# Softmax steps of three units joined on VectorE, and the padding split and moved on GpSimd

**Profile.** How to read it: one execution, slowest core, us unless ns; L and a number is a source line. 1 busy time by engine, 2 the same in 40 slices (tenths; PEclk the granted TensorE clock), 3 DMA queues, 4 the chain that set the end, 5 groups by cost and what they waited for, 6 DMA issues and landing times. The chain is left out here.

```text
span 1056.1 us, 37484 instructions; the slowest of 8 cores (1046.8 to 1056.1 us)
## 1 busy us (share of the span) xinstructions
PE 914.1 (87%) x15696; PEld 714.5 (68%) x15696; DVE 836.4 (79%) x1800; ACT 729.7 (69%) x1467; POOL 691.6 (65%) x943
## 2 busy tenths in 40 slices
PE   1899999999989999899998999799998999796281
PEld 1677777877667777677776777677776777575241
DVE  3366665699877899689986999779986899788787
ACT  0576665678767888578775888578875788675442
POOL 0644444667675778677766777667776777775753
PEclk9999999999998999899998999899998999898586
DMA  7400003000300013000300003000000000000111
GB/s 196 131 3 2 3 2 94 3 14 23 118 26 16 26 40 105 18 16 27 117 27 16 18 26 118 19 24 27 26 26 16 18 27 27 18 25 25 44 44 70
DMA packets 18168, 42.77 MB, mean 40 GB/s; under 512 B 2896, under 2 KB 15440, under 8 KB 17104
## 3 DMA queue, kind: packets, MB, share of 16 engines
q1 hardware_dynamic: 16400, 39.00, 11.3%
q10 hardware_dynamic: 1600, 1.37, 0.6%
HBM read 20.64 MB, written 19.73 MB: 38 GB/s over the span
## 5 line engine op out<-in xcount | busy, mean ns | idle before, releaser
L894 POOL TENSOR_TENSOR yt<-yt,prod 128x448 f32<-128x448 f32 (+1 forms) x240 | 253.3, 1055 | 205.0 <-ACT prod L747 185.7
L1190 DVE SCALAR_TENSOR_TENSOR psC<-x1m,weff,psC 128x392 f32<-128x392 f32 (+1 forms) x434 | 273.0, 629 | 10.8 <-ACT psC L723 8.1
L865 POOL TENSOR_TENSOR sT<-sT,mx 128x392 f32<-128x392 f32 x192 | 160.3, 844 | 81.4 <-DVE mx L1078 78.4
L693 ACT ACTIVATE P<-sT 128x392 f32<-128x392 f32 x192 | 102.8, 536 | 124.6 <-POOL sT L865 124.4
L391 PE MATMUL psR<-xn,wm 128*128 128x400 f32 x384 | 172.3, 531 | 8.5 <-ACT nt L647 3.6
L872 POOL TENSOR_TENSOR P<-P,rc 128x392 f32<-128x392 f32 x192 | 160.7, 851 | 19.3 <-DVE rc L1092 19.3
L1071 DVE TENSOR_TENSOR sT<-psS,BM 128x392 f32<-128x392 f32 x192 | 107.4, 560 | 61.9 <-PE psS L412 59.4
L468 PE MATMUL psO<-PT,V 49*32 49x49 f32 x6144 | 110.1, 210 | 50.1 <-ACT PT L703 49.0
L468 PEld LDWEIGHTS psO<-PT,V 49*32 49x32 f32 x6144 | 83.0, 109 | 95.7 <-ACT PT L703 65.9
L747 ACT ACTIVATE prod<-x1t,weff 128x448 f32<-128x448 f32 (+1 forms) x240 | 139.1, 631 | 3.3 <-POOL yt L894 2.6
L391 PE MATMUL psR<-wm,xn 128*128 128x192 f32 x512 | 137.6, 351 | 0.4 <-ACT kt L675 0.4
(11 more groups left out here) (112 smaller groups left out, 1852.8 us busy)
## 6 DMA issues: line engine op xcount, KB each, us to landing
Xm<-in_x SPq DMA_DIRECT2D x7, 1568.0 KB, 8.5
out<-ym SPq DMA_DIRECT2D x55, 196.0 KB, 1.9
Xt<-in_x SPq DMA_DIRECT2D x16, 392.0 KB, 10.7
out<-yt SPq DMA_DIRECT2D x23, 224.0 KB, 2.1
Xm<-in_x SPq DMA_DIRECT2D x2, 784.0 KB, 11.4
out<-ym SPq DMA_DIRECT2D x7, 224.0 KB, 1.9
out<-yt SPq DMA_DIRECT2D x7, 140.0 KB, 1.8
out<-Xm SPq DMA_DIRECT2D x2, 224.0 KB, 2.2
```

Source lines behind the costliest of these rows:

```text
L865: TT(v, v, per_window(mx[:, u, :]), ALU.subtract).then_inc(centred, 1)
L894: TT(acc, acc, product(q, i), ALU.add).then_inc(conv_p, 1)
L1190: v_.scalar_tensor_tensor(out=out, in0=v, scalar=weff[:, n % 2, 0, tap:tap + 1], in1=acc, op0=ALU.mult, op1=ALU.add).then_inc(conv_m, 1)
```

**Starting point.**

| | before |
|---|---|
| time, median of 3 runs | 1059.71 us (1057.87 to 1079.25) |
| profiled execution, time and span of its slowest core | 1058.13 us, 1056.1 us |
| PE busy | 914.1 us, 87% |
| DVE busy | 836.4 us, 79% |
| ACT busy | 729.7 us, 69% |
| POOL busy | 691.6 us, 65% |
| ACT exponential waiting for POOL centring | 124.4 us, 93 times, longest 6.3 us |
| POOL tail sums waiting for ACT products | 185.7 us, 58 times |
| PE attention times V waiting for ACT | 49.0 us, 25 times, longest 5.3 us |

**Task.**

```
x = x + swin(gn(x))     # x: 64 x 56 x 56 x 192, f32; gn: 32 groups
                        # swin: windows of 7x7 shifted by 3, 6 heads of 32 channels:
                        #   softmax(q k' + bias + mask) v, then a projection with bias
x = x + dwconv(gn(x))   # depthwise 3x3, zero padding, plus bias
```

**Change tried.** VectorE's bias add, maxima, sums and reciprocals each cover all three units in one operation, so their semaphores count 1 per strip. The padding is written 13 slots behind instead of 12, in two pieces. On ScalarE and GpSimd the exponentials, products, tail sums and scaling have other places in the slot.

```diff
 # TensorE
-                pe.wait_ge(biased, upto(3, g - 1, 3))
+                pe.wait_ge(biased, upto(1, g - 1, 1))
...
-                pe.wait_ge(biased, upto(3, g + 1, u + 1))
+                pe.wait_ge(biased, upto(1, g + 1, 1))
 # ScalarE, slot
                     normalise(*m, 1)
-                if live(*s):
-                    exponentials(*s, 0)
-                if live(*m):
                     split(*m)
+                if tail:
+                    products(*c, c[1] % 2 * 2 + 0)
                 if live(*b):
                     evacuate_qk(*b, 0)
                 if live(*o):
                     evacuate_pt(*o, 0)
                 if live(*s):
-                    exponentials(*s, 1)
+                    exponentials(*s, 0)
                 if live(*b):
                     evacuate_qk(*b, 1)
+                if live(*s):
+                    exponentials(*s, 1)
                 if live(*o):
                     evacuate_pt(*o, 1)
...
                 if tail:
-                    products(*c, c[1] % 2 * 2 + 0)
+                    products(*c, c[1] % 2 * 2 + 1)
                 if live(*b):
                     evacuate_v(*b, 0)
...
                 if live(*b):
                     evacuate_v(*b, 1)
-                if tail:
-                    products(*c, c[1] % 2 * 2 + 1)
 # GpSimd
-            def pads(n):
+            def pads(n, part):
...
+                R, C = MAIN_ROWS, TAIL_ROWS
+                if part:
+                    return rows(n, R, C, fill, fixes, copy)   # the eight row fills and copies, as before
+                after(1, n, 11)
+                pool.wait_ge(resid, upto(4, gidx(n, STRIPS - 1), 4))
+                copy(x1main(n, 1, R - 2, 1, 3), x1main(n, 1, R - 2, 57, 3)).then_inc(fixed, 1)
...
+                fixes(4)
 # GpSimd, slot
                 if live(*s):
                     centre(*s, 0)
                     centre(*s, 1)
-                if streamed(*c1, 2 * TAIL_DRAIN):
-                    add_products(*c1, c1[1] % 2 * 2 + 1)
-                if live(*s):
                     centre(*s, 2)
-                    normalise(*s, 0)
                 if tail:
                     add_products(*c, c[1] % 2 * 2 + 0)
+                if closes(*e3):
+                    pads(e3[0], 0)
                 if live(*s):
+                    normalise(*s, 0)
                     normalise(*s, 1)
                     normalise(*s, 2)
...
                 if closes(*e2):
                     conv_weights(e2[0])
-                    pads(e2[0])
+                if closes(*e3):
+                    pads(e3[0], 1)
+                if tail:
+                    add_products(*c, c[1] % 2 * 2 + 1)
 # VectorE
-            def add_bias(n, r, u):
+            def add_bias(n, r):
                 g = gidx(n, r)
-                dve.wait_ge(s_done, upto(3, g, u + 1))
+                dve.wait_ge(s_done, upto(3, g, 3))
+                dve.wait_ge(centred, upto(3, g - 1, 3))
+                dve.wait_ge(exped, upto(3, g - 1, 3))
...
-                v_.tensor_tensor(sT[:, u, :], psS[:, u, 0:TOK], BM[:, int(r == STRIPS - 1), u, :],
+                v_.tensor_tensor(sT[:, :, :], psS[:, :, 0:TOK], BM[:, int(r == STRIPS - 1), :, :],
                                  ALU.add).then_inc(biased, 1)
...
+                dve.wait_ge(exped, upto(3, g, 3))
+                src = P[:, r % 2, :].rearrange("p (s j) -> p s j", j=64)[:, :, 0:L]
+                v_.reduce_sum(sm[:, :, :].rearrange("p u w -> p (u w)"), src, AX.X).then_inc(summed, 1)
 # VectorE, slot after
                 if live(*s):
                     add_bias(*s)
                     maxima(*s)
                 if live(*e):
                     residual(*e, 0)
                     residual(*e, 1)
                 if c == (IMAGES - 1, 0):
                     tail_diagonals()
                 if conv:
                     convolve(*c, 1)
                     convolve(*c, 2)
                     convolve(*c, 3)
                 if live(*e):
                     x1_statistics(*e)
                 if closes(*e):
                     norm_gather(1, e[0])
                 if conv:
                     convolve(*c, 4)
                 if live(*s):
                     sums(*s)
                 if conv:
                     convolve(*c, 5)
                 if live(*s):
                     reciprocals(*s)
                 if conv:
                     convolve(*c, 6)
```

More of the change, by code:

```diff
@@ L861, in centre @@
                 g = gidx(n, r)
-                pool.wait_ge(maxed, upto(3, g, u + 1))
+                pool.wait_ge(maxed, upto(1, g, 1))
                 v = sT[:, u, :].rearrange("p (w j) -> p w j", j=L)
@@ L868, in normalise @@
                 g = gidx(n, r)
-                pool.wait_ge(recip, upto(3, g, u + 1))
+                pool.wait_ge(recip, upto(1, g, 1))
                 v = P[:, r % 2, u * WIN * 64:(u + 1) * WIN * 64].rearrange("p (w j) -> p w j", j=64)[:, :, 0:L]
@@ L940, in conv_weights, with rows @@
                 TT(b2[:, p, :], bpc[:, :], mw[:, :], ALU.add).then_inc(gn[1], 1)
-            def pads(n):
[L944 to L963, removed]
+            def rows(n, R, C, fill, fixes, copy):
                 fill(x1main(n, 54, 1, 0, XW), 1, XW, 0)
@@ L978, in pads, with fill, fixes @@
                 fixes(12)
+            def pads(n, part):
+                copy = nc.gpsimd.tensor_copy
+                def fill(dst, rows, cols, tl, p0=0):
+                    z = zeros[p0:128, 0:rows * cols].rearrange("p (r c) -> p r c", c=cols)
+                    v = mfill[p0:128, tl:tl + 1].unsqueeze(2).to_broadcast([128 - p0, rows, cols])
+                    TT(dst, z, v, ALU.subtract).then_inc(fixed, 1)
+                def fixes(done):
+                    pool.wait_ge(fixed, upto(FIX, n, done, IMAGES - 1))
+                R, C = MAIN_ROWS, TAIL_ROWS
[4 more added lines that the diff above has]
+                copy(x1main(n, 1, R - 2, 1, 3), x1main(n, 1, R - 2, 57, 3)).then_inc(fixed, 1)
+                copy(x1tail(n, 0, 128, 1, C - 2, 1, 3), x1tail(n, 0, 128, 1, C - 2, 57, 3)).then_inc(fixed, 1)
+                fixes(1)
+                fill(x1main(n, 0, R, 0, XW)[:, :, 0:58:57], R, 2, 0)
+                fixes(2)
+                fill(x1tail(n, 0, 128, 0, C, 0, XW)[:, :, 0:58:57], C, 2, 1)
+                fixes(4)
             def slot(n, r):
                 s, m, c = stage(n, r, LAG_SCORES), stage(n, r, LAG_NORM), stage(n, r, LAG_TAIL)
-                c1 = stage(n, r, LAG_TAIL + 1)
                 a1, a2 = stage(n, r, LAG_STATS + 1), stage(n, r, LAG_STATS + 2)
-                e1, e2 = stage(n, r, LAG_PROJ + 1), stage(n, r, LAG_PROJ + 2)
+                e1, e2, e3 = (stage(n, r, LAG_PROJ + k) for k in (1, 2, 3))
                 tail = streamed(*c, 2 * TAIL_DRAIN)
@@ L1062, in x_statistics, with maxima, sums, reciprocals @@
                 v_.bn_stats(st1[:, 0, r, :], xmain(n, r)).then_inc(x_stats, 1 if r < STRIPS // 2 else 2)
-            def add_bias(n, r, u):
+            def add_bias(n, r):
                 g = gidx(n, r)
-                dve.wait_ge(s_done, upto(3, g, u + 1))
+                dve.wait_ge(s_done, upto(3, g, 3))
+                dve.wait_ge(centred, upto(3, g - 1, 3))
+                dve.wait_ge(exped, upto(3, g - 1, 3))
                 if g == 0:
                     dve.wait_ge(bias_table, 1)
-                v_.tensor_tensor(sT[:, u, :], psS[:, u, 0:TOK], BM[:, int(r == STRIPS - 1), u, :],
+                v_.tensor_tensor(sT[:, :, :], psS[:, :, 0:TOK], BM[:, int(r == STRIPS - 1), :, :],
                                  ALU.add).then_inc(biased, 1)
-            def maxima(n, r, u):
+            def maxima(n, r):
                 g = gidx(n, r)
-                dve.wait_ge(biased, upto(3, g, u + 1))
-                v_.reduce_max(mx[:, u, :], sT[:, u, :].rearrange("p (w j) -> p w j", j=L), AX.X).then_inc(maxed, 1)
-            def sums(n, r, u):
+                dve.wait_ge(biased, upto(1, g, 1))
+                v_.reduce_max(mx[:, :, :].rearrange("p u w -> p (u w)"), sT[:, :, :].rearrange("p u (w j) -> p (u w) j", j=L),
+                              AX.X).then_inc(maxed, 1)
+            def sums(n, r):
                 g = gidx(n, r)
[L1083 to L1087, removed]
+                dve.wait_ge(exped, upto(3, g, 3))
+                src = P[:, r % 2, :].rearrange("p (s j) -> p s j", j=64)[:, :, 0:L]
+                v_.reduce_sum(sm[:, :, :].rearrange("p u w -> p (u w)"), src, AX.X).then_inc(summed, 1)
+            def reciprocals(n, r):
                 g = gidx(n, r)
-                dve.wait_ge(summed, upto(3, g, u + 1))
-                dve.wait_ge(probs, upto(3, g - 1, u + 1))
-                v_.reciprocal(rc[:, u, :], sm[:, u, :]).then_inc(recip, 1)
+                dve.wait_ge(summed, upto(1, g, 1))
+                dve.wait_ge(probs, upto(3, g - 1, 3))
+                v_.reciprocal(rc[:, :, :], sm[:, :, :]).then_inc(recip, 1)
             def o_lows(n, r):
@@ L1202, in slot @@
```

(15 more changed lines are left out.)

**Estimate beforehand.** TensorE was taken to set the pace in ordinary slots, with GpSimd's padding starving it once per image. Gains of 38 + 12 less 4 made 46 us, forecasting 1013 us, range 993 to 1033.

**After the run.** The kernel now needs 3.1% less time.

The changed kernel took 1025.88 us (median, 1024.22 to 1026.94), 0.969 of the time before (95% interval 0.966 to 0.971). The profiled execution took 1025.67 us with a span of 1023.9 us, against 1058.13 and 1056.1 us. Runs in which one die was slowed are left out of every ratio and move no median given here by more than 1 us.

The account below looks back on a forecast made before the run.

Parts of the forecast that it names:

- VectorE's joined operations: On VectorE, three operations becoming one: earlier partial outputs may save 0.2 us in each of 64 slots, 12 us.
- What comes back from the padding: In the padding slot, of ScalarE's 6.26 us idle about 4.3 return, plus 1.2 of clock: 38 us over seven images.
- The reordered tail: Products ahead of Q's evacuation and the later padding at the end were to cost about 4 us.
- The way to the other side: Early products delay Q's evacuation 1 us every slot, stall moves one slot on: 64 us lost, about 1078; slower chance 0.03.

**Why the prediction was right in direction and too large in size.**

**The main cause.** The kernel became 33 us faster because the new lists of ScalarE and GpSimd won far more than the padding's new place lost. ScalarE now evacuates Q and the first transposed probabilities ahead of the first exponential, so a late centring starves TensorE much less. With the joined operations and the padding in its old slot, the kernel took 1102.4 us under the old lists and 1005.7 under the new ones, 97 us less and 52 less than the kernel before (1057.6 beside it); the padding's move as it was made then gave 20 back, to 1025.9. The place of the first two exponentials is shown to be needed: put back alone it gave 1181.1 us, slower than the kernel before. The other parts made alone to the kernel before gained nothing: VectorE's joined operations and new order gave 1102.4 us and the padding's move 1062.5, with 1058.5 for the kernel before beside them. The new lists alone on the kernel before were not tried, nor GpSimd's list or the early products apart from the exponentials, so what each of these brings stays open.

**The bottleneck was named rightly for the padding, and in part for ordinary slots.** The prediction said that TensorE sets the pace in ordinary slots and that, once per image, GpSimd's padding holds the centring, the exponential and with them TensorE back. The slot that held it took 22.5 to 23.2 us in images 2 to 6 (counted from 0) and takes 13.5 now, and over six images 55 us went. But in the very stretch of an ordinary slot that it quoted VectorE was busier than TensorE, 13.07 of 13.40 us against 12.79, and in some slots VectorE sets the pace, as said below.

**What comes back from the padding: the step that failed.** The prediction took the 6.26 us that ScalarE sat idle, let the first convolution tap wait until about 2 us into the next slot, added 1.2 us for the clock, and so counted 5.5 us of net gain in each of seven images, 38 us. Both sides of this balance were mis-sized. What was to be won is TensorE's loss, not ScalarE's idle time. In the kernel before TensorE idled 5.3 us in such a slot of images 2 to 6 and lost another 3.7 to 4.4 to work at the lower clock. In image 4 the slot took 23.20 us with TensorE busy 17.94, where one without the stall takes 13.5:

```profile
549.49:572.69 23.20, 17.94 (x252) 14.52 (x249) 13.45 (x29) 11.36 (x25) 15.41 (x33) 0.78 0.03 12
559.68 0.88 PE L468 MATMUL psO<-PT,V 49*32 49x49 f32 x32 [5.26 <-ACT PT L703]
```

What is given back is larger too. In the changed kernel the second piece ended 2.5 us into the next slot, much as forecast, but ScalarE, whose list had become shorter at its end, had been free since 435.97 us and waited 3.94 us for it. Behind the tap came, among others, 1.8 us of early products and then Q; TensorE idled 3.19 us and lost another 3.2 at half clock. The slot took 19.9 instead of 13.5 us. So in images 2 to 6 about 3.0 us came back, 2.1 of idle time and 0.9 of clock, where the prediction had 4.3 and 1.2. And only six images had the stall before, while seven have the new one: 55 us won less 44 given back is 11, not 38. With the second padding piece written directly behind the first, and nothing else changed, the kernel took 984.5 us: the tap's wait alone was worth 41 us. With the whole padding back in its old slot it took 1005.7 us. So under the new lists the move a slot later loses 20 us as it was made, and gains 21 with both pieces early in that slot.

**VectorE's joined operations: the size right, the way to it not.** The prediction gave them 12 us, 0.2 in each slot by earlier partial outputs, and held that VectorE is not the limit. Split into three again at the same places, the kernel took 1037.4 us, 11.5 us more, and the projection waited 24.2 us for VectorE instead of 13.9. But in the profiles that came from three of an image's eight slots, 0.5 to 0.7 us in each. In one of them VectorE was busy 13.3 of 13.8 us with the units apart and 12.7 of 13.1 joined, with TensorE busy 12.7 in both, so VectorE was the limit there. Most slots that TensorE fills (13.5 us) kept their length. The gain holds only under the new lists: VectorE's part alone on the kernel before cost 44 us (1102.4 against 1058.5). With it the exponentials' wait for the centring grew from 124.4 to 185.1 us, since a maximum over three units ends later than the first unit's did and the first exponential stood in front of work that TensorE needed. GpSimd's scaling also waited 209.0 us for the reciprocals instead of 19.3; how much each of the two cost was not separated. The prediction had priced VectorE's part as if the lists did not matter to it. The operation itself went from three of 560 ns to one of 1383. The Trainium skill's page "VectorE: DVE Perf Modes", in its section on the TRN2 errata, gives (N + 151) / 0.96 ns for an fp32 two-input add, an estimate of 1382 ns for 1176 elements; the trace agrees.

**The reordered tail was priced with the wrong sign.** The prediction took 4 us off for early products and later padding. Instead the slots in which the next image's norm is due fell from 14.9 to 13.1 us, 12 us in all. With the units apart they took 13.8 us, so about 4 of the 12 belong to the joined operations and 8 to the lists. In the kernel before GpSimd came to that norm behind tail sums that had waited for ScalarE's late products, and ScalarE then waited for the norm:

```profile
583.86 2.42 POOL L894 TENSOR_TENSOR yt<-yt,prod 128x448 f32<-128x448 f32 x2 [3.83 <-ACT prod L747]
590.29 0.72 ACT L641 ACTIVATE xn<-Xm,nb,rs 128x392 f32<-128x392 f32 x1 [2.73 <-POOL nb L921]
```

Now the products come earlier and half of the tail sums behind the norm, and ScalarE's wait for it went from 17.8 us to 2.7 in all. No run moved these alone. With both padding pieces early the slots took 13.1 us as well, though ScalarE waited 9.9 us for the norms, so that wait is not the whole of it.

**The way to the other side.** The prediction said that early products could hold Q's evacuation back in every slot and that the stall could only move one slot on. The first half did not occur in ordinary slots: most took 12.6 to 13.5 us, and ScalarE waited for TensorE's Q (65.6 us in 45 times) instead of coming late to it. In the long slot it did, for 1.8 us. The second half came true in part: a stall of 6.4 us, where the forecast had counted a wait of 2.

**What to carry to other kernels.**

The list of an engine that works in order, as ScalarE does here, is a queue: put what the bottleneck engine waits for ahead of anything that may itself have to wait, and only then join operations upstream, since a joined operation hands over its first part later. When side work is moved to a later place, find its first consumer and see where that stands in its own engine's list; here the consumer was the first entry of the next slot. Price a stall by the idle time of the engine that sets the pace, not of the one that holds it up, and for TensorE add the time at half clock that may follow, even when the idle time is only a few us. Ask slot by slot which engine is the busiest: here it was TensorE in most and VectorE in some.

**What the hardware showed unexpectedly.**

The granted TensorE clock in steps of 2 us through the long slot of the changed kernel (PE busy is the first engine column, PEclk the third number from the end):

```profile
440.00:442.00 2.00, 2.00 (x11) 1.34 (x9) 1.97 (x5) 1.96 (x3) 1.86 (x3) 1.00 0.00 0
442.00:444.00 2.00, 0.05 (x1) 0.00 (x0) 1.97 (x6) 1.98 (x4) 2.00 (x3) 1.00 0.20 72
444.00:446.00 2.00, 0.76 (x33) 0.64 (x33) 0.46 (x1) 2.00 (x6) 1.86 (x3) 0.85 0.00 0
446.00:448.00 2.00, 2.00 (x13) 2.00 (x11) 0.00 (x0) 1.39 (x4) 0.43 (x1) 0.50 0.04 8
...
450.00:452.00 2.00, 2.00 (x37) 1.41 (x36) 2.00 (x5) 1.15 (x3) 1.73 (x3) 0.50 0.00 0
452.00:454.00 2.00, 2.00 (x45) 1.83 (x43) 0.75 (x2) 1.52 (x4) 1.84 (x3) 0.95 0.17 65
```

After 3.2 us without a matmul the clock fell to 0.50, the 1.2 GHz level, and rose again while TensorE worked without a pause. The half clock cost as much as the idle time, 3.2 us each. The Trainium skill's page "TensorE: Matmul & The Clock Gate", in Part 1, says that idling sends the clock to its lower level of 1.2 GHz and that sustained work releases it; the trace agrees, with 1.00, 0.50 and 0.95 in turn.

A shorter gap brought the fall in some slots and not in others. With the padding's move alone on the kernel before, TensorE idled 1.7 us in the slot that used to hold the padding. Two such slots, of images 2 and 6, with the same number of matmul records:

```profile
308.93:327.42 18.49, 16.77 (x252) 13.47 (x249) 13.28 (x29) 11.02 (x24) 12.26 (x24) 0.82 0.04 15
795.57:810.87 15.30, 13.60 (x252) 10.90 (x249) 12.37 (x25) 10.80 (x24) 11.20 (x23) 1.00 0.05 18
```

The same gap cost about 5.0 us in the first, with a mean clock of 0.82, and 1.8 in the second at 1.00, against a slot of 13.5. What decides between the two no run here shows.
